# Sixteen-head attention block on one core: head pairs in a new order, and unsplit float32 scores

## The chip, the cores and the metric

The kernel runs on one core of one Trainium2 chip. The metric is the device time of one execution in microseconds (us). The engines are TensorE (PE in the profile; PEld is its weight load), VectorE (DVE), ScalarE (ACT), GpSimd (POOL) and SyncE (SP).

## The reference

One transformer block in float32, on x of 32 x 256 x 128. Cut to what matters:

```
def attention(x):                      # 16 heads of 64, DIM = 128
    h = silu(x @ W1.T + b1) @ W2.T + b2
    q, k, v = split(h @ Wg.T + bg, 3)  # each n x 1024, 16 heads of 64
    dots = q @ k.T * 64 ** -0.5        # per batch and head, 256 x 256
    dots = where(j >= i + 64, -inf, dots)
    return (softmax(dots) @ v, heads side by side) @ Wo.T + bo

x = x + attention(layernorm(x))
x = x + gelu(layernorm(x) @ w1 + b1) @ w2 + b2
```

## The kernel before

**Work and stages.** The 32 batch elements are worked in 16 groups of two (512 rows, `GROUP`). In a group the 16 heads make 8 pairs, and a pair with one batch element is a slot: 16 slots per group, `s = 2 * pair + b`. A slot has two heads (two row halves of the array for the scores, two column halves for the values) and two blocks of 128 queries; the mask leaves 192 keys for the first block and 256 for the second. After the 16 groups comes the feed-forward part in 16 steps (`f_steps`), which the change does not touch.

**Float32 out of float32r.** Most products are split: an operand is held as a high part and the remainder (`w_hi`, `w_lo`, both float32r), and `split_product` (L171) adds three products, high-high, high-low and low-high. The projections and, before, the scores (`scores`, L446) work so: for each block of queries three products `k_hi,q_hi`, `k_lo,q_hi`, `k_hi,q_lo`, each for the two heads. `q_hi` and `k_hi` are written by ScalarE (L640, L643), `q_lo` and `k_lo` by VectorE (L788), all from one PSUM bank `qk_ps`. The values (L489) and the transposes (L471) use unsplit float32; a float32 product of L489 shows as two records in the profile.

**The order of a slot.** Every engine has its order written out by hand in its `group`; semaphores tie them. On TensorE a slot `s` is (L495 to L516): the scores of `s`; the values of `s - 3`; one projection of `task_a(s)`, which is the keys' in even slots and the queries' in odd ones, for a pair one or two ahead; the transposes of the probabilities of `s - 2`; in odd slots one pair's share of the output projection (L173 to L175 with `o_hi`, `o_lo`); and in 12 of 16 slots one further step of `TASK_B`: a quarter of the values' projection (`v`), the transposes of the next group's input (`tx`), the products with W1 and W2 (`m1`, `m2`) or the transposes of the group before's result (`ty`).

**What follows a slot's scores.** VectorE adds the mask and takes row maxima from the two PSUM banks `s_ps` (`row_maxima`, L817, four instructions with a read of the accumulator each), writes `neg_max` (L824); ScalarE takes the exponentials with row sums (L631); VectorE inverts the sums (L829); GpSimd multiplies (L298). TensorE transposes the result into `t_ps` (L471), ScalarE and VectorE copy one bank each to `probs_t` (L662, L869). After the values, ScalarE adds the bias into `o_f32` (L622), GpSimd splits it into `o_hi` and `o_lo` (L309, L312). `s_ps` holds one slot, so the scores of `s` wait for `max_done` of slot `s - 1` (L452). `qk_ps` holds one projection, so a projection waits until the one before it has been copied out (`free`, L397).

**VectorE's order in a slot** (L873 on): row maxima, reciprocals of the slot before, the low part of queries or keys, `probs_t` copy, a step of `TASK_B`; and in single slots the layer norm's moments (`MOMENTS_AT`), the normalised input (`NORMAL_AT`, L805) and the pieces of silu, which is made of Exp, an addition, reciprocals (L861) and a product on GpSimd (L317).

**The start.** Before the first slot the first group's input is normalised, transposed, multiplied with W1, put through silu in halves (L917, L919), split, and multiplied with W2 (L173 with `s_hi`), while GpSimd makes the low parts of the weights (L349, L360).

Of the kernel before, what the change touches and what calls it, by code (L numbers as in the profile page):

```python
# [65 lines left out]
def preln_block(nc, x, w1t, w2t, wgt, wot, fw1, fw2, biases, out):  # L66
    ctx = ExitStack()
    with ctx:
# [9 lines left out]
        neg_b1 = sb("neg_b1", [P, 1])  # L78
# [23 lines left out]
        q_hi = sb("q_hi", [P, 2, GROUP], F32R)  # L102
        q_lo = sb("q_lo", [P, 2, GROUP], F32R)

        k_hi = sb("k_hi", [P, 2, GROUP], F32R)
        k_lo = sb("k_lo", [P, 2, GROUP], F32R)
        v = sb("v", [P, BLOCKS, HEADS * HEAD_DIM])
        o_f32 = sb("o_f32", [P, 2, SEQ])
# [37 lines left out]
        silu_step, s_ready = sem("silu_step"), sem("s_ready")  # L146
        silu0_step, s0_hi_ready = sem("silu0_step"), sem("s0_hi_ready")
        m2_done, h_hi_ready, h_ready = sem("m2_done"), sem("h_hi_ready"), sem("h_ready")
        q_done, q_hi_ready, q_ready = sem("q_done"), sem("q_hi_ready"), sem("q_ready")
        k_done, k_hi_ready, k_ready = sem("k_done"), sem("k_hi_ready"), sem("k_ready")  # L150
# [8 lines left out]
        o_read, y_ready, ty_done, x1_ready = sem("o_read"), sem("y_ready"), sem("ty_done"), sem("x1_ready")  # L159
# [27 lines left out]
        FIRST_K_PS, FIRST_Q1_PS, FIRST_V1_PS = o_ps, t_ps[0], pv_ps  # L187
# [9 lines left out]
        def task_a(s):  # L197

            kind, pair = ("q", (s + 3) // 2) if s % 2 else ("k", (s + 2) // 2)
            return kind, pair // PAIRS, pair % PAIRS  # L200
# [5 lines left out]
        def out_pair(s):  # L206


            if s % 2 == 0:
                return None  # L210
            pair = (s - 7) // 2
            return (0, pair) if pair >= 0 else (-1, pair + PAIRS)


        MOMENTS_AT, DEVIATIONS_AT, NORMAL_AT = 0, 1, 2
        F_MOMENTS_AT, F_DEVIATIONS_AT, F_NORMAL_AT = 5, 6, 7
        SILU_AT = {6: (0,), 7: (1, 2), 8: (3,)}
        SILU_START, SILU_PRODUCT, SILU_PARTS = 5, 9, 10
# [48 lines left out]
        def _(pool):  # L267
# [34 lines left out]
            def values_parts(g, s, pair, first):  # L302

                p, cols = s // 2 % 2, slice(s % 2 * SEQ, s % 2 * SEQ + SEQ)
                if not (first and s < 4):
                    pool.wait_ge(o_read, pair - 1)
# [89 lines left out]
        def _(pe):  # L396
# [49 lines left out]
            def scores(it, s, first):  # L446
# [4 lines left out]
                if not (first and s == 0):  # L451
                    pe.wait_ge(max_done, g * 2)  # L452
# [563 lines left out]
```

## Time and profile before

| | us |
|---|---|
| median of 3 runs | 1291.34 (1291.06 to 1291.96) |
| the profiled execution, device time | 1289.1 |
| its span in the trace | 1287.3 |
| granted TensorE clock, mean | 0.995 |
| busy: PE / PEld / DVE / ACT / POOL | 1253.4 / 922.8 / 1007.1 / 1053.8 / 876.7 |

The span runs from the first to the last instruction of the trace; the device time is 1.8 us longer. Busy time is the union of an engine's instructions; matmuls are pipelined, so that one's shown duration reaches into the next's, and the distance between two starts is what one costs.

### The profile page before, as it was taken

To read this page: it belongs to the slowest core of one execution; us is meant where nothing else is said; L and a number is where in the kernel's file an instruction comes from. 1 tells how busy PE (TensorE), PEld (TensorE's weight loads), DVE (VectorE), ACT (ScalarE), POOL (GpSimd) and SP (SyncE) were. 2 spreads that over 40 slices of the span, in tenths; PEclk is the share of its full clock that TensorE was granted. 3 is DMA by queue.
4 is the path that set the end of the run, shared out by engine and by line. 5 is a ranking of instruction groups with operands and counts; after the bars stand their busy time and mean duration, and the time that the engine had idled before them with its cause. 6 is when DMAs were issued, how large, how long until landed. Compare 5 with 4: busy or idle time off the path is not lost.

```text
span 1287.3 us, 33461 instructions
## 1 busy us (share of the span) xinstructions
PE 1253.4 (97%) x9460; PEld 922.8 (72%) x9460; DVE 1007.1 (78%) x3685; ACT 1053.8 (82%) x3159; POOL 876.7 (68%) x1692
## 2 busy tenths in 40 slices
PE   5999999999999999999999999999999999998998
PEld 2777777777777777777777777777777777775776
DVE  6877878787878778787878787787878787776996
ACT  2888888888888888888888888888888888886886
POOL 5576767667676767677676767676776767675563
PEclk8999999999999999999999999999999999999999
DMA  7000000000000000000000000000000000000111
GB/s 216 2 2 2 2 1 0 1 0 1 0 1 0 0 1 0 1 0 1 0 1 0 1 1 0 1 0 1 0 1 0 1 1 0 2 2 1 41 41 50
DMA packets 12419, 12.10 MB, mean 9 GB/s; under 512 B 544, under 2 KB 10016, under 8 KB 12192
## 3 DMA queue, kind: packets, MB, share of 16 engines
q1 hardware_dynamic: 12320, 11.16, 2.9%
q14 instruction: 83, 0.68, 0.2%
q8 instruction: 16, 0.26, 0.1%
HBM read 6.96 MB, written 4.19 MB: 9 GB/s over the span
## 4 chain that ended last, share of the span: by engine, by line
PE 89%; DVE 8%; issue 2%; ACT 0%; POOL 0%; DMA 0%; DVEq 0%; POOLq 0%; ACTq 0%
PE bank L489 18%; PE bank L459 18%; PE bank L471 17%; PE bank L173 14%; PE bank L175 10%; PE bank L174 10%; DVE xn L805 2%; DVE o_lo L787 1%; DVE stats L793 1%; DVE x_all L951 1%; PE bank L413 1%; DVE s_lo L787 1%; PE bank L435 1%; DVE xnt_lo L787 0%; DVE work L817 0%
## 5 line engine op out<-in xcount | busy, mean ns | idle before, releaser
L298 POOL TENSOR_SCALAR work<-work,inv_sum 128x192 f32<-128x192 f32 (+1 forms) x1024 | 446.3, 455 | 315.5 <-DVE inv_sum L829 315.4
L631 ACT ACTIVATE work<-work,neg_max 128x192 f32<-128x192 f32 (+1 forms) x1024 | 480.7, 475 | 0.0
L817 DVE CUSTOM_DVE_ANT_0 work<-bank,mask 128x192 f32<-128x192 f32 (+1 forms) x1024 | 335.6, 384 | 94.9 <-PE bank L459 75.4
L471 PE MATMUL bank<-ident,work 128*128 128x128 f32 x2048 | 265.2, 272 | 1.6 <-POOL work L298 1.4
L471 PEld LDWEIGHTS bank<-ident,work 128*128 128x128 f32 x2048 | 238.6, 140 | 37.7 <-POOL work L298 2.8
L489 PE MATMUL bank<-work,v 128*64 128x256 f32 (+1 forms) x2048 | 250.3, 365 | 7.6 <-issue 7.4
L312 POOL TENSOR_TENSOR o_lo<-o_f,o_hi 128x256 fp32r<-128x256 f32 x256 | 189.7, 741 | 21.3
L631 ACT ACTIVATION_READ_ACCUMULATOR work<-work,neg_max 128x1 f32 x1024 | 196.6, 192 | 0.0
L489 PEld LDWEIGHTS bank<-work,v 128*64 128x64 f32 x2048 | 126.2, 136 | 80.1 <-issue 11.9
L459 PE MATMUL bank<-k_hi,q_hi 64*128 64x192 f32 (+1 forms) x1024 | 168.5, 326 | 0.2 <-DVE row_max L817 0.2
L869 DVE COPY work<-bank 128x448 f32<-128x448 f32 x256 | 157.4, 615 | 1.8 <-PE bank L471 1.8
L459 PEld LDWEIGHTS bank<-k_hi,q_hi 64*128 64x128 f32 x1024 | 96.7, 185 | 83.9 <-issue 82.4
L646 ACT COPY v<-bank 128x512 f32<-128x512 f32 x128 | 75.2, 588 | 87.8 <-PE bank L175 87.8
L788 DVE SCALAR_TENSOR_TENSOR q_lo<-bank,bias,q_hi 128x512 fp32r<-128x512 f32 x128 | 95.7, 748 | 65.1 <-ACT q_hi L622 64.9
L622 ACT ACTIVATE o_f<-bank,bias 128x256 f32<-128x256 f32 x256 | 118.3, 462 | 31.3 <-PE bank L489 30.7
L459 PE MATMUL bank<-k_lo,q_hi 64*128 64x192 f32 (+1 forms) x1024 | 142.7, 275 | 0.0
L459 PE MATMUL bank<-k_hi,q_lo 64*128 64x192 f32 (+1 forms) x1024 | 142.7, 274 | 0.0
L788 DVE SCALAR_TENSOR_TENSOR k_lo<-bank,bias,k_hi 128x512 fp32r<-128x512 f32 x128 | 96.0, 750 | 58.6 <-ACT k_hi L622 57.5
L662 ACT COPY work<-bank 128x448 f32<-128x448 f32 x256 | 134.1, 524 | 1.7 <-PE bank L471 1.5
L173 PE MATMUL bank<-h_hi,w_hi 128*128 128x512 f32 x256 | 127.9, 500 | 0.3 <-DVE q_lo L788 0.2
L309 POOL TENSOR_SCALAR o_hi<-o_f 128x256 fp32r<-128x256 f32 x256 | 104.1, 406 | 6.1 <-ACT o_f L622 2.5
L622 ACT ACTIVATE k_hi<-bank,bias 128x512 fp32r<-128x512 f32 x128 | 87.2, 681 | 22.4 <-PE bank L175 22.4
(103 smaller groups left out, 2236.1 us busy)
## 6 DMA issues: line engine op xcount, KB each, us to landing
out<-x_all SPq DMA_DIRECT2D x16, 256.0 KB, 2.3
work<-in_wgt SPq DMA_DIRECT2D x1, 1536.0 KB, 6.6
x_all<-in_x SPq DMA_DIRECT2D x2, 256.0 KB, 4.9
late_raw<-in_wot SPq DMA_DIRECT2D x1, 512.0 KB, 7.7
late_raw<-in_fw SPq DMA_DIRECT2D x2, 256.0 KB, 7.8
work<-in_w1t SPq DMA_DIRECT2D x1, 64.0 KB, 2.5
work<-in_w2t SPq DMA_DIRECT2D x1, 64.0 KB, 2.9
bias<-in_biases SPq DMA_DIRECT2D x1, 16.0 KB, 2.6
```

The source lines that it names most:

```text
L173: eng.matmul(out_ap, w[0], a[0], start=first, stop=False)
L298: last = pool.tensor_scalar(a, a, inv_sum[:, s % 4, 2 * hd + i:2 * hd + i + 1], 1.0, ALU.mult, ALU.mult)
L312: pool.tensor_tensor(o_lo[:, p, cols], o_f32[:, s % 2, :], o_hi[:, p, cols].bitcast(F32), ALU.subtract).then_inc(o_ready, 1)
L459: last = pe.matmul(s_ps[hd][:, M_OFF[i]:M_OFF[i] + KEYS[i]], q[head, p % 2, queries], k[head, p % 2, keys], start=n == 0, stop=n == 2)
L471: last = pe.transpose(t_ps[hd][:, SEQ * n + P * i:SEQ * n + P * (i + 1)], probs[:, s % 4, hd, SEQ * i + P * j:SEQ * i + P * (j + 1)], iden ...
L489: last = pe.matmul(dst, v[:, 2 * b + j, head:head + HEAD_DIM], src, start=j == 0, stop=j == 1)
L622: return act.activation(dst, src, ACT.Identity, bias=bias[:, col:col + 1])
L631: last = act.activation(a, a, ACT.Exp, bias=neg_max[:, s % 4, n:n + 1], scale=SCALE, accum_out=row_sum[:, s % 4, n:n + 1])
L662: act.copy(probs_t[:, s % 2, 0, PT_FROM:], t_ps[0][:, PT_FROM:]).then_inc(pt_ready[0], 1)
L788: return dve.scalar_tensor_tensor(out=dst, in0=src, scalar=bias[:, col:col + 1], in1=hi.bitcast(F32), op0=ALU.add, op1=ALU.subtract)
L817: last = dve.tensor_tensor_reduce(out=probs[:, s % 4, hd, SEQ * i:SEQ * i + KEYS[i]], in0=s_ps[hd][:, M_OFF[i]:M_OFF[i] + KEYS[i]], in1=ma ...
L869: dve.tensor_copy(probs_t[:, s % 2, 1, PT_FROM:], t_ps[1][:, PT_FROM:]).then_inc(pt_ready[1], 1)
```

## The change

The 16 slots of a group become 8 units, one for each pair. A unit `u` on TensorE: the scores of batch element 0; the values of pair `u - 2` for both batch elements in one run; the scores of element 1; the keys' projection of the next pair; transposes of slot `2u - 2`; a step of `B_EARLY`; the queries' projection of the next pair; transposes of slot `2u - 1`; the output projection's share of pair `u - 2`; a step of `B_LATE`. Queries and keys are held as one float32 array each (`q_all`, `k_all`, one buffer): ScalarE writes the queries, VectorE the keys, and the scores are one float32 product per head and block where three float32r products stood. `o_f32` holds a pair, so ScalarE's bias and GpSimd's split are one instruction of 512 columns where two of 256 stood. Silu becomes `(tanh(z/2) + 1) * z/2`: Tanh on ScalarE, two VectorE instructions. The waits for `pv_done` before the copies to `probs_t`, and for `o_read` before the split on GpSimd, are gone; the output projection's last share counts `om_done`. The new line numbers are some lines lower than those of before (L442 for L459, L473 for L489, L454 for L471, L169 to L171 for L173 to L175, L813 for L817, L820 for L824, L831 for the copy of the keys, L859 for L869).

```diff
-        TASK_B = {0: ("v", 0, 2), 1: ("v", 0, 3), 2: ("v", 0, 4), 3: ("tx", 1, 0), 4: ("m1", 1, 0),
-                  6: ("v", 0, 5), 7: ("v", 0, 6), 8: ("v", 0, 7), 9: ("ty", -1, 0),
-                  12: ("m2", 1, 0), 14: ("v", 1, 0), 15: ("v", 1, 1)}
+        B_EARLY = {0: ("v", 0, 2), 1: ("v", 0, 3), 2: ("ty", -1, 0), 3: ("v", 0, 5), 4: ("v", 0, 6),
+                   5: ("v", 0, 7), 7: ("v", 1, 0)}
+        B_LATE = {1: ("tx", 1, 0), 2: ("v", 0, 4), 3: ("m1", 1, 0), 6: ("m2", 1, 0), 7: ("v", 1, 1)}
...
+        MOMENTS_AT, NORMAL_AT, SILU_AT = 0, 1, 4
...
                 for i in range(2):
                     queries = slice(b * SEQ + i * P, b * SEQ + (i + 1) * P)
                     keys = slice(b * SEQ, b * SEQ + KEYS[i])
-                    for n, (q, k) in enumerate(((q_hi, k_hi), (q_hi, k_lo), (q_lo, k_hi))):
-                        for hd in range(2):
-                            head = slice(hd * HEAD_DIM, (hd + 1) * HEAD_DIM)
-                            last = pe.matmul(s_ps[hd][:, M_OFF[i]:M_OFF[i] + KEYS[i]], q[head, p % 2, queries],
-                                             k[head, p % 2, keys], start=n == 0, stop=n == 2)
+                    for hd in range(2):
+                        head = slice(hd * HEAD_DIM, (hd + 1) * HEAD_DIM)
+                        last = pe.matmul(s_ps[hd][:, M_OFF[i]:M_OFF[i] + KEYS[i]], q_all[head, queries],
+                                         k_all[head, keys], start=True, stop=True)
...
+            def unit(it, u, first, last, prev):
+                scores(it, u, 0, first)
+                if not (first and u < 2):
+                    values(*pair_before(it, u, 2), first and u == 2)
+                scores(it, u, 1, first)
...
+                if more:
+                    free(("q", it, u))
+                    do(("k", *following))
+                if not (first and u == 0):
+                    before, p = pair_before(it, u, 1)
+                    transposes(before, 2 * p, first and u == 1)
+                if present(B_EARLY.get(u), first, last):
...
+                if more:
+                    free(("k", *following))
+                    do(("q", *following))
+                if not (first and u == 0):
+                    transposes(before, 2 * p + 1, False)
...
+                if not (first and u < 2):
+                    out_projection(*pair_before(it, u, 2), first)
+                if present(B_LATE.get(u), first, last):
...
-                    identity(q_hi[:, i % 2, :], ps[:, :], B_QKV + i).then_inc(q_hi_ready, 1)
+                    identity(q_all[:, :], ps[:, :], B_QKV + i).then_inc(q_ready, 1)
...
-                    low(k_lo[:, i % 2, :], ps[:, :], k_hi[:, i % 2, :], B_QKV + PAIRS + i).then_inc(k_ready, 1)
+                if kind == "k":
+                    dve.wait_ge(k_done, it * 8 + i + 1)
+                    dve.tensor_scalar(k_all[:, :], ps[:, :], bias[:, B_QKV + PAIRS + i:B_QKV + PAIRS + i + 1],
+                                      None, ALU.add).then_inc(k_ready, 1)
```

VectorE's order in a unit is: row maxima of `2u`; reciprocals of `2u - 1`; in single units the moments (0), the normalised input (1), the product of silu (4); row maxima of `2u + 1`; the keys' copy; the copy to `probs_t` of slot `2u - 2`; the step of `B_EARLY`; reciprocals of `2u`; the copy of slot `2u - 1`; the step of `B_LATE`. ScalarE's is: exponentials of `2u - 1`; `o_f32` of pair `u - 2`; the first head's exponentials of `2u`; a copy to `probs_t`; the second head's; `B_EARLY`; the queries' copy; a copy to `probs_t`; `B_LATE`.

TensorE, in the loop over the groups, slot 2 of before (`bank` is PSUM, `work` the probabilities or their transposes):

```order
L459 MATMUL bank<-k_hi,q_hi 128x192 x2
L459 MATMUL bank<-k_lo,q_hi 128x192 x2
L459 MATMUL bank<-k_hi,q_lo 128x192 x2
L459 MATMUL bank<-k_hi,q_hi 128x256 x2
L459 MATMUL bank<-k_lo,q_hi 128x256 x2
L459 MATMUL bank<-k_hi,q_lo 128x256 x2
L489 MATMUL bank<-work,v 64x256 x2
L489 MATMUL bank<-work,v 64x192 x2
L173 MATMUL bank<-h_hi,w_hi 128x512
L174 MATMUL bank<-h_lo,w_hi 128x512
L175 MATMUL bank<-h_hi,w_lo 128x512
L471 MATMUL bank<-ident,work 128x128 x8
```

The first half of a unit of the change on TensorE:

```order
L442 MATMUL bank<-k_all,q_all 128x192 x2
L442 MATMUL bank<-k_all,q_all 128x256 x2
L473 MATMUL bank<-work,v 64x256 x2
L473 MATMUL bank<-work,v 64x192 x2
L473 MATMUL bank<-work,v 64x256 x2
L473 MATMUL bank<-work,v 64x192 x2
L442 MATMUL bank<-k_all,q_all 128x192 x2
L442 MATMUL bank<-k_all,q_all 128x256 x2
L169 MATMUL bank<-h_hi,w_hi 128x512
L170 MATMUL bank<-h_lo,w_hi 128x512
L171 MATMUL bank<-h_hi,w_lo 128x512
L454 MATMUL bank<-ident,work 128x128 x8
```

Between one slot's scores and the next slot's there stands only the values' run now; before, the values, a projection, the transposes and mostly a further step stood there. The second half of the same unit on TensorE, where L169 with `w_hi,h_hi` is a step of `B_EARLY`, the next three the queries' projection and the last three the output projection:

```order
L169 MATMUL bank<-w_hi,h_hi 128x512
L170 MATMUL bank<-w_lo,h_hi 128x512
L171 MATMUL bank<-w_hi,h_lo 128x512
L169 MATMUL bank<-h_hi,w_hi 128x512
L170 MATMUL bank<-h_lo,w_hi 128x512
L171 MATMUL bank<-h_hi,w_lo 128x512
L454 MATMUL bank<-ident,work 128x128 x8
L169 MATMUL bank<-o_hi,w_hi 128x512
L170 MATMUL bank<-o_lo,w_hi 128x512
L171 MATMUL bank<-o_hi,w_lo 128x512
```

The two projections of a pair, which stood one slot apart, now have one run of transposes and at most one step between them, and the second overwrites the bank of the first. VectorE before, end of an even slot's row maxima and what follows (with the semaphores waited for):

```order
L817 ISA work,row_max<-bank,mask 128x256
L817 ISA row_max 128x1
L824 TENSOR_SCALAR neg_max<-row_max 128x4 [waits max_done]
L829 RECIPROCAL inv_sum<-row_sum 128x4 [waits exp_done]
L788 SCALAR_TENSOR_TENSOR k_lo<-bank,bias,k_hi 128x512 [waits k_hi_ready]
L869 COPY work<-bank 128x448 [waits pv_done,t_done]
```

and in the change, at the end of the row maxima of slot `2u + 1`:

```order
L813 ISA work,row_max<-bank,mask 128x256
L813 ISA row_max 128x1
L820 TENSOR_SCALAR neg_max<-row_max 128x4 [waits max_done]
L831 TENSOR_SCALAR k_all<-bank,bias 128x512 [waits k_done]
L859 COPY work<-bank 128x448 [waits t_done]
L825 RECIPROCAL inv_sum<-row_sum 128x4 [waits exp_done]
L859 COPY work<-bank 128x448 [waits t_done]
```

The keys' copy stands behind the row maxima of the scores that TensorE issued just ahead of the keys' projection, and both `probs_t` copies of a unit stand behind it.

## Rows read from the trace of the kernel before

**Rows 1.** The page: granted clock in 40 slices; chain that ended last, by engine.

```profile
PEclk8999999999999999999999999999999999999999
PE 89%; DVE 8%; issue 2%; ACT 0%; POOL 0%; DMA 0%; DVEq 0%; POOLq 0%; ACTq 0%
```

**Rows 2.** Windows of 71 us: busy time and instructions of each engine, PEclk.

```profile
387.00:458.00 71.00, 70.61 (x560) 52.12 (x558) 55.86 (x214) 59.80 (x188) 50.17 (x102) 1.00 0.00 1
```

**Rows 3.** Timeline, PE, slots 2 and 3: start us, length us, instructions.

```profile
605.25 0.35 PE L459 MATMUL bank<-k_hi,q_hi 64*128 64x192 f32 x2
605.44 0.27 PE L459 MATMUL bank<-k_lo,q_hi 64*128 64x192 f32 x2
605.55 0.28 PE L459 MATMUL bank<-k_hi,q_lo 64*128 64x192 f32 x2
...
605.92 0.29 PE L459 MATMUL bank<-k_hi,q_lo 64*128 64x256 f32 x2
606.14 0.98 PE L489 MATMUL bank<-work,v 128*64 128x256 f32 x8
607.05 0.50 PE L173 MATMUL bank<-h_hi,w_hi 128*128 128x512 f32 x1
...
607.63 0.40 PE L175 MATMUL bank<-h_hi,w_lo 128*128 128x512 f32 x1
607.86 1.04 PE L471 MATMUL bank<-ident,work 128*128 128x128 f32 x8
608.65 0.48 PE L173 MATMUL bank<-w_hi,h_hi 128*128 128x512 f32 x1
...
609.21 0.40 PE L175 MATMUL bank<-w_hi,h_lo 128*128 128x512 f32 x1
609.53 0.35 PE L459 MATMUL bank<-k_hi,q_hi 64*128 64x192 f32 x2
...
612.92 0.48 PE L173 MATMUL bank<-o_hi,w_hi 128*128 128x512 f32 x1
...
613.71 0.60 PE L413 MATMUL bank<-ident,xn 128*128 128x128 f32 x4
```

**Rows 4.** Timeline of all engines, first group, from a score to its row maxima.

```profile
36.05 0.74 DVE L788 SCALAR_TENSOR_TENSOR k_lo<-bank,bias,k_hi 128x512 fp32r<-128x512 f32 x1
...
36.73 0.31 PE L459 MATMUL bank<-k_hi,q_lo 64*128 64x256 f32 x2
...
36.97 0.19 PEld L173 LDWEIGHTS bank<-h_hi,w_hi 128*128 128x128 f32 x1
...
37.24 0.36 DVE L817 CUSTOM_DVE_ANT_0 work<-bank,mask 128x192 f32<-128x192 f32 x1 [0.44 <-PE bank L459]
...
38.48 0.08 DVE L817 DVE_READ_ACCUMULATOR2_ANT row_max<- 128x1 f32 x1
38.60 0.17 DVE L824 TENSOR_SCALAR neg_max<-row_max 128x4 f32<-128x4 f32 x1
38.68 0.17 DVE L829 RECIPROCAL inv_sum<-row_sum 128x4 f32<-128x4 f32 x1
```

**Rows 5.** Groups by form, 300 to 1140 us: count | busy us, mean ns.

```profile
L852 DVE TENSOR_SCALAR z<-bank,bias 128x512 f32<-128x512 f32 x11 | 8.2, 743 | 0.0
```

**Rows 6.** Timeline, DVE: the moments of one group, then its normalised input.

```profile
600.73 0.86 DVE L793 BATCH_NORM_STATS2 stats<-x_all 128x6 f32 x4
601.74 0.38 DVE L798 BATCH_NORM_AGGREGATE mean_var<-stats 128x2 f32<-128x6 f32 x4 [0.15 <-DVE stats L793]
602.19 0.36 DVE L817 CUSTOM_DVE_ANT_0 work<-bank,mask 128x192 f32<-128x192 f32 x1
...
609.98 1.91 DVE L805 TENSOR_SCALAR xn<-x_all,mean_var,rstd 128x128 f32 x4
```

**Rows 7.** Timeline of all engines, the start.

```profile
21.25 5.05 DVE L787 TENSOR_TENSOR s_lo<-z,s_hi 128x256 fp32r<-128x256 f32 x2
...
26.35 0.80 PE L173 MATMUL bank<-s_hi,w_hi 128*128 128x512 f32 x1 [9.79 <-DVE s_lo L787]
```

More of the change, by code:

```diff
@@ L300, in normalise, with values_parts @@
                 last.then_inc(norm_done, 1)
[L302 to L306, printed above, removed]
-                pool.wait_ge(o_f32_ready, g + 1)
+            def values_parts(pair, p):
+                pool.wait_ge(o_f32_ready, pair + 1)
                 pool.sem_inc(pool_passed, 1)
-                pool.tensor_scalar(o_hi[:, p, cols], o_f32[:, s % 2, :], 1.0, 1.0, ALU.mult,
+                pool.tensor_scalar(o_hi[:, p % 2, :], o_f32[:, :], 1.0, 1.0, ALU.mult,
@@ L345, in _ @@
+            def group(it, first=False, last=False):
+                for u in range(PAIRS):
+                    unit(it, u, first, last)
             inverse_deviations(0, mv_ready, rstd_step, rstd_ready)
@@ new lines, in values @@
+                    pe.wait_ge(pt_ready[hd], pair * 2 + 2)
+                pe.wait_ge(v_ready, it * 8 + p // 4 * 4 + 4)
+                if not (first and p == 0):
+                    pe.wait_ge(o_f32_ready, pair)
+                for b in range(2):
+                    for j in range(2):
+                        for hd in (j, 1 - j):
+                            head = (2 * p + hd) * HEAD_DIM
+                            dst = pv_ps[hd * HEAD_DIM:(hd + 1) * HEAD_DIM, b * SEQ + PT_FROM * j:(b + 1) * SEQ]
+                            src = probs_t[:, b, hd, (SEQ, PT_FROM)[j]:(2 * SEQ, SEQ)[j]]
+                            last = pe.matmul(dst, v[:, 2 * b + j, head:head + HEAD_DIM], src,
+                                             start=j == 0, stop=j == 1)
@@ L517, in group @@
+            def group(it, first=False, last=False):
+                prev = ("v", it, 1)
+                for u in range(PAIRS):
+                    prev = unit(it, u, first, last, prev)
                 return prev
@@ L545, in _ @@
             prev = group(end, last=True)
-            transposes(end, SLOTS - 2, False)
             def f_transpose_x(c):
@@ L622, in identity, with exponentials @@
                 return act.activation(dst, src, ACT.Identity, bias=bias[:, col:col + 1])
-            def exponentials(g, s, first):
+            def exponentials(g, s, heads=(0, 1)):
                 act.wait_ge(neg_ready, g + 1)
-                for hd in range(2):
+                for hd in heads:
                     for i in range(2):
@@ L693, in _ @@
+            def group(it, first=False, last=False):
+                for u in range(PAIRS):
+                    unit(it, u, first, last)
             act.wait_ge(consts_ready, 2)
@@ L701, in _ @@
             act.copy(w_hi[:, W_V:W_O], w_raw[:, W_V:W_O]).then_inc(wg_hi_ready, 1)
-            for half in range(2):
-                cols = slice(half * SEQ, half * SEQ + SEQ)
-                act.wait_ge(silu0_step, 2 * half + 2)
-                act.copy(s_hi[:, cols], z1[:, cols]).then_inc(s0_hi_ready, 1)
+            act.wait_ge(silu_ready, 1)
+            act.copy(s_hi[:, :], z1[:, :]).then_inc(s_hi_ready, 1)
             evacuate(("m2", 0, 0))
@@ L903, in _ @@
+            def group(it, first=False, last=False):
+                for u in range(PAIRS):
+                    unit(it, u, first, last)
             dve.wait_ge(x_in, 16)
```

366 lines of the change are left out of this document (158 added, 208 removed).

## The prediction

> **What bounds the kernel now.** I read the page first: the chain that ended last is TensorE for 89% and the granted clock stands at the full level in all but the first slice [rows 1]. Then a table of windows: in a stretch of 71.0 us, which holds one group (558 of its records by the code, 560 counted), TensorE is busy 70.6 us, VectorE 55.9, ScalarE 59.8, GpSimd 50.2 [rows 2]. So TensorE never waits, and what a wait costs it is paid in full, 16 groups long. Last the timeline of TensorE over two slots [rows 3]: the distance between starts is the price of a step. Scores cost 606.14 - 605.25 = 0.89, the values' run 607.05 - 606.14 = 0.91, a projection behind it 0.81, eight transposes 0.79, a projection or output share behind transposes 0.79 (613.71 - 612.92). A product that follows another at the same tiling costs 0.23 (607.86 - 607.63), and 0.32 when scores come next (609.53 - 609.21).
>
> **TensorE's own work, with nothing waiting, per pair.**
> *Values.* Two float32 blocks of 256 and 192 columns. 0.91 is well met by 448 columns x 4 / 2.4 GHz = 0.75, with the two heads side by side, and 0.16 for entering and leaving the column halves. Two runs become one: 1.66 for 1.82, **-0.16**.
> *Scores.* Before: three products of 192 at a pitch of 0.11, the first with 0.19, and 0.22 from the last start to the values [rows 3]. Float32 in row halves is not in the trace. Its nearest row is the values' run, float32 in column halves with the same columns: 0.75. Entering costs 0.19 less the 0.08 that 192 columns stream, 0.11; leaving 0.22 less the 0.107 of 256 columns, say 0.10. That makes 0.96 for 0.89, **+0.14** for two. The lower bound is one column per cycle in each of the two records (0.37 + 0.21 = 0.58), the upper one no overlap of the two heads (1.49 + 0.21 = 1.70). I take 0.96, since the value rows fit at the same columns; both bounds stand below as rivals.
> *Turns.* Scores followed a projection-like step twice per pair, now once (the second scores follow the values): **-0.09**. The queries' product saves its exposed weight load only if it need not wait, and it will wait: nothing.
> Sum -0.11 per pair, x 128 = **-14 us**.
>
> Here a rule weighs against the change. By the value rows float32 streams four times per column, and the pitch of 0.11 for 192 columns shows that the three float32r products were not at their 0.08. The Trainium skill, FP8 and Floating Point Precision, section TensorE Precision Notes, has true float32 make four passes through the array. Scaled by four thirds of three products, the score would cost 1.19 and the sum be 77 us worse on scores where the rows give +18; the trace agrees with the four passes, not with the scaling.
>
> **The wait of the queries' projection.** It overwrites `qk_ps`, so it waits for VectorE's copy of the keys, which stands behind the row maxima of the second scores. I count from the end E of the last score product. VectorE starts 0.20 later (36.73 + 0.31 to 37.24), reaches `neg_max` 1.36 after that, the next instruction 0.08 on [rows 4]. The keys' copy is like the addition from PSUM of 512 columns, 0.74 [rows 5]; TensorE loads 0.18 after such an end (36.05 + 0.74 to 36.97) [rows 4]. Sum: E + 2.56. TensorE has the keys' projection starting at E - 0.07 (a 256-column pass shows its 0.21 and a tail of 0.17, and the next step starts 0.10 after its 0.21), then 0.81, transposes 0.79 and an early step of 0.79: E + 2.32. **Wait 0.24** in units 3, 4, 5, 7 and nominally 0, 1. In unit 2 the early step is four transposes (0.44): 0.59. Unit 6 has none: 1.03.
> VectorE is late for the second maxima where something stands between the two. The scores' ends are 1.66 + 0.96 = 2.62 apart. VectorE needs 0.20 + 1.36 + 0.08 + 0.09 = 1.73 for the first, and the moments about 1.3 (600.73 to 602.12, less overlap) or the normalised input 1.9 [rows 6]: late by 0.2 and 0.8 against 2.82. So unit 0 waits 0.46, unit 1 1.05. Silu's 0.67 in unit 4 fits. Sum per group: 0.46 + 1.05 + 0.59 + 1.03 + 4 x 0.24 = **4.1 us**.
>
> **The wait of the second scores.** They need both banks read. VectorE has read them at E + 0.20 + 1.32 + 0.05 = E + 1.57, and TensorE comes out of the values at E - 0.07 + 1.66 = E + 1.59: no wait, by a hair. After `tx`, `m1` or `m2` as late step (units 1, 3, 6) ScalarE's copy and VectorE's half (0.7 + 0.03 + 0.66) end about 0.25 after the point where the maxima could start: **0.6 us** per group together.
> Waits: 4.7 x 16 = **+75 us**.
>
> **What else moves.** ScalarE loses the keys' copy and one entry to `o_f32` per pair, VectorE the reciprocals of silu, GpSimd the product of silu: all beside TensorE, worth nothing. The queries' copy has transposes and the output share, 1.58 us, as cover; if ScalarE came over 0.8 late there, the next scores would wait. The copies to `probs_t` have output share and scores, 1.7 us. Tanh adds no table load: the order has two in both kernels. No DMA moves.
> *The start.* The two `s_lo` of 256 columns took 5.05 us beside GpSimd's weights and TensorE waited 9.79 us for them [rows 7]. The shorter silu brings them ahead of GpSimd's long last instruction: **-6 us**, bounds 0 and -9.8.
>
> **Sum** against the profiled execution: 1289.1 - 14 + 75 - 6 = 1344. The median of the runs is 2.2 above it: **1346 us**, 4% slower. The loss is the price of two short cycles through VectorE that the slots' order had kept apart.
>
> **Rivals.**
> *The waits don't come* (the other side). The place is the queries' projection; the mechanism, that VectorE has the keys' copy done by E + 2.14, because maxima and copy run faster with less beside them on the engine. It would give 1346 - 75 = 1271. It decides from waits under 1.2 us per group (20 us in all) instead of 4.7. For it: TensorE's margin is missed by 0.24 only. Against it: maxima and copy are single instructions with steady rows [rows 4, 5], and units 1 and 6 alone cost 2.
> *Row halves don't overlap in float32.* +0.75 on 256 scores, 192 us, less some 28 of VectorE's lateness: 1510. For it: no row shows this form. Against: float32r row halves and float32 column halves both overlap [rows 3].
> *Float32 passes stream once.* -0.37 on 256 scores is -96; VectorE's lateness grows by 0.37 in five units (+30), and the shorter last pass lets TensorE arrive 0.09 earlier at both waits (+23): 1303. Even then slower. The value rows speak against it.
> *The clock.* If waits of up to 1.05 us brought the granted clock to 1.2 GHz for a twentieth of the loop, streams there double: +58, 1404. Against: the transposes and values before kept it full, and TensorE stays busy for over nine tenths.
> That the scores aren't shorter at all, though three products became one, is part of the forecast.
>
> **How the numbers follow.** Forecast 0.79; waits don't come 0.05; no overlap 0.07; one stream 0.05; clock 0.04. A tenth of a microsecond on either chain through VectorE is worth 13 us at each of the two waits, 26 together; the float32 entry 0.08 to 0.17 gives -8 to +15, the start +6 or -4. All at once they would reach 1308 to 1393; as they hardly come together, the forecast's own range is 1315 to 1388. To hold eight in ten it also takes in the one-stream case at 1303: **1300 to 1390**. What stays outside is the first rival, the missing overlap and the clock (0.16), and the forecast's thin ends. A measurement of this kernel tells 0.2% (2.6 us) from no change. Only the first rival is on the faster side: faster 0.04, within 0.2% 0.02, slower 0.94.
>
> **What the profile would show.** Scores: two starts of the form float32, 64 rows, about 0.96 to the next step; 1.7 or 0.6 would be the rivals. Values 1.66. Idle TensorE before the projection that reads `h_hi` as the second of a unit, released by VectorE's `k_all`, 128 times (less the start), mean about 0.5, longest in units 1 and 6; idle before the second scores released by `row_max` in three units of eight. Group period 74.5 for 71.0. Granted clock full. First product with `s_hi` near 20 us for 26.35. The prediction is wrong if the waits' sum is under 40 or over 110 us, or if another releaser (queries on ScalarE, `probs_t`, GpSimd) shows over 10 us.

## The result: 4.0% slower, and the profile after

The changed kernel takes 1342.72 us (median of four runs, 1342.33 to 1343.11) where the kernel before took 1291.34: a ratio of 1.0397, 95% interval 1.0379 to 1.0415. The forecast was 1346 in a range of 1300 to 1390. The span of the profiled execution is 1340.5 us for 1287.3, 53.2 more.

The page of the kernel after: busy time, granted clock, and the chain that ended last by engine, to be held against [rows 1].

```profile
PE 1266.0 (94%) x8436; PEld 904.8 (67%) x8436; DVE 856.9 (64%) x3492; ACT 974.6 (73%) x2902; POOL 812.9 (61%) x1421
...
PEclk9899999999999999999999999999999999998999
...
PE 63%; DVE 27%; issue 8%; ACT 1%; POOL 1%; DVEq 1%; DMA 0%; SPq 0%; POOLq 0%; ACTq 0%
```

TensorE's part of the chain fell from 89% to 63% and VectorE's rose from 8% to 27%, though VectorE is busy for 857 us where it was busy for 1007. Less work, and more of it on the path: this is what a wait on a lightly loaded engine looks like. The view of waits for 300 to 1140 us names it (engine, line, releaser: us in total, times, longest):

```profile
PEld bank L169 <- DVE k_all L831: 65.2, 91, 1.8
...
PEld bank L442 <- DVE row_max L813: 31.8, 90, 0.5
```

The totals hold time in which a weight load would have lain hidden anyway, so I take the waits from distances between starts. The timeline of an ordinary unit (unit 3 of a group), from the second scores to the queries' product:

```profile
576.01 1.03 PE L442 MATMUL bank<-k_all,q_all 64*128 64x192 f32 x8
...
576.97 0.50 PE L169 MATMUL bank<-h_hi,w_hi 128*128 128x512 f32 x1
577.24 0.36 DVE L813 CUSTOM_DVE_ANT_0 work<-bank,mask 128x192 f32<-128x192 f32 x1 [1.00 <-PE bank L442]
...
577.77 1.03 PE L454 MATMUL bank<-ident,work 128*128 128x128 f32 x8
...
578.56 0.48 PE L169 MATMUL bank<-w_hi,h_hi 128*128 128x512 f32 x1
578.61 0.17 DVE L820 TENSOR_SCALAR neg_max<-row_max 128x4 f32<-128x4 f32 x1
578.71 0.75 DVE L831 TENSOR_SCALAR k_all<-bank,bias 128x512 f32<-128x512 f32 x1
...
579.52 0.19 PEld L169 LDWEIGHTS bank<-h_hi,w_hi 128*128 128x128 f32 x1 [0.45 <-DVE k_all L831]
```

The scores cost 0.96 (576.97 - 576.01), the keys' product 0.80, the transposes 0.79. TensorE's own work fills 3.33 us up to the queries' product (3.34 where nothing waits, in e1 below); the product stands at 3.51. The keys' copy ran from 578.71 to 579.46, and the load followed 0.06 later. The wait is 0.17.

Where the 53.2 us lie: the first scores start 7.7 us earlier (25.60 for 33.33); the first group takes 74.0 for 65.5, +8.5; each of the 14 groups of the loop 74.21 for 71.03, together +44.5; the last group 66.8 for 64.1, +2.7; and what follows the last score 135.2 for 130.0, +5.2. Of these 5.2 about 1.5 are the pace of the feed-forward steps, which differs between executions (last section).

### The profile page after: what moved, and what is told of

It reads as the page before. It is cut to its first block, busy times and chain, and to the rows that moved or that the text cites. A ratio compares the mean times of both kernels' runs of the same rounds, so it can differ in the third digit from the quotient of the medians.

```text
span 1340.5 us, 29967 instructions
## 1 busy us (share of the span) xinstructions
PE 1266.0 (94%) x8436; PEld 904.8 (67%) x8436; DVE 856.9 (64%) x3492; ACT 974.6 (73%) x2902; POOL 812.9 (61%) x1421
## 4 chain that ended last, share of the span: by engine, by line
PE 63%; DVE 27%; issue 8%; ACT 1%; POOL 1%; DVEq 1%; DMA 0%; SPq 0%; POOLq 0%; ACTq 0%
PE bank L442 16%; DVE work L813 12%; PE bank L454 11%; PE bank L169 11%; PE bank L473 8%; PE bank L171 8%; PE bank L170 8%; DVE k_all L831 4%; DVE xn L801 3%; DVE stats L789 1%; DVE o_lo L783 1%; DVE row_max L813 1%; DVE neg_max L820 1%; DVE x_all L941 1%; DVE mean_var L794 1%
## 5 line engine op out<-in xcount | busy, mean ns | idle before, releaser
L813 DVE CUSTOM_DVE_ANT_0 work<-bank,mask 128x192 f32<-128x192 f32 (+1 forms) x1024 | 338.6, 387 | 212.9 <-PE bank L442 200.6
L442 PE MATMUL bank<-k_all,q_all 64*128 64x192 f32 (+1 forms) x2048 | 264.7, 377 | 10.8 <-DVE row_max L813 9.6
L454 PE MATMUL bank<-ident,work 128*128 128x128 f32 x2048 | 265.4, 272 | 0.6 <-DVE work L859 0.4
L454 PEld LDWEIGHTS bank<-ident,work 128*128 128x128 f32 x2048 | 239.2, 140 | 36.2 <-DVE work L859 0.6
L859 DVE COPY work<-bank 128x448 f32<-128x448 f32 x256 | 158.4, 619 | 156.9 <-PE bank L454 156.9
L442 PEld LDWEIGHTS bank<-k_all,q_all 64*128 64x128 f32 x2048 | 161.7, 187 | 94.0 <-issue 53.4
L473 PE MATMUL bank<-work,v 128*64 128x256 f32 (+1 forms) x2048 | 222.0, 359 | 0.0
L473 PEld LDWEIGHTS bank<-work,v 128*64 128x64 f32 x2048 | 135.7, 136 | 84.2 <-issue 37.8
L301 POOL TENSOR_TENSOR o_lo<-o_f,o_hi 128x512 fp32r<-128x512 f32 x128 | 164.2, 1283 | 10.7
L169 PE MATMUL bank<-h_hi,w_hi 128*128 128x512 f32 x256 | 128.4, 502 | 41.9 <-DVE k_all L831 39.5
L615 ACT ACTIVATE o_f<-bank,bias 128x512 f32<-128x512 f32 x128 | 88.0, 687 | 79.0 <-PE bank L473 76.1
L169 PEld LDWEIGHTS bank<-h_hi,w_hi 128*128 128x128 f32 x256 | 48.0, 187 | 134.4 <-DVE k_all L831 90.4
L615 ACT ACTIVATE q_all<-bank,bias 128x512 f32<-128x512 f32 x128 | 88.0, 687 | 64.8 <-PE bank L171 64.5
L170 PE MATMUL bank<-h_lo,w_hi 128*128 128x512 f32 x256 | 101.8, 398 | 0.0
L171 PE MATMUL bank<-h_hi,w_lo 128*128 128x512 f32 x256 | 101.5, 396 | 0.0
L831 DVE TENSOR_SCALAR k_all<-bank,bias 128x512 f32<-128x512 f32 x128 | 95.7, 748 | 1.8 <-PE bank L171 1.8
L169 PE MATMUL bank<-o_hi,w_hi 128*128 128x512 f32 x192 | 89.9, 468 | 4.4 <-POOL o_lo L301 2.1
```

The lines of the kernel that those rows point to most:

```text
L169: eng.matmul(out_ap, w[0], a[0], start=first, stop=False)
L170: eng.matmul(out_ap, w[0], a[1], start=False, stop=False)
L171: return eng.matmul(out_ap, w[1], a[0], start=False, stop=last)
L301: pool.tensor_tensor(o_lo[:, p % 2, :], o_f32[:, :], o_hi[:, p % 2, :].bitcast(F32), ALU.subtract).then_inc(o_ready, 1)
L442: last = pe.matmul(s_ps[hd][:, M_OFF[i]:M_OFF[i] + KEYS[i]], q_all[head, queries], k_all[head, keys], start=True, stop=True)
L454: last = pe.transpose(t_ps[hd][:, SEQ * n + P * i:SEQ * n + P * (i + 1)], probs[:, s % 4, hd, SEQ * i + P * j:SEQ * i + P * (j + 1)], iden ...
```

## The experiments

All were timed in three rounds, beside the kernel before on the same chip (1292.4, 1292.3 and 1292.0 us for the three batches). My theory: TensorE loses its time at the queries' product, since the bank that it overwrites is copied out by a VectorE that first has to do the row maxima of the second scores; the float32 scores themselves cost little. Rivals: the float32 scores carry the loss; some other part of the new order does; or the waits would come back elsewhere once one is removed.

**e1: the keys' copy, and the first copy to `probs_t`, ahead of the second row maxima** (VectorE's `unit`).

```diff
-                row_maxima(n * 2 + 1, 2 * u + 1, first)
                 more = not (last and u == PAIRS - 1)
...
                     evacuate(("k", *ahead))
                 if not (first and u == 0):
                     probs_t_out(n * 2 - 2, 0)
+                row_maxima(n * 2 + 1, 2 * u + 1, first)
```

> VectorE's keys' copy and its first copy to probs_t stand ahead of the second row maxima; nothing else moves. Theory (the loss is TensorE waiting for the keys' copy behind the maxima): the waits before the queries' projection, 4.1 us per group in the changed kernel's trace, go but for some 0.2, so 1342.7 - 62 = 1281 us, faster than the kernel before at 1291. Rival 1 (the loss lies in TensorE's own work, float32 scores and tile turns): 1343 as it is. Rival 2 (the maxima, now about 2 us later, make exponentials, sums and transposes late): half of the gain goes, about 1310, with idle time released by GpSimd or ScalarE.

Measured: 1276.18 us (1275.49 to 1277.56), ratio 0.9879 [0.9863, 0.9896]. The loop's group went from 74.21 to 70.07. The timeline of one unit:

```profile
605.83 1.03 PE L442 MATMUL bank<-k_all,q_all 64*128 64x192 f32 x8
...
607.60 1.03 PE L454 MATMUL bank<-ident,work 128*128 128x128 f32 x8
607.79 0.75 DVE L831 TENSOR_SCALAR k_all<-bank,bias 128x512 f32<-128x512 f32 x1 [1.74 <-PE bank L171]
...
608.82 0.48 PE L169 MATMUL bank<-h_hi,w_hi 128*128 128x512 f32 x1
...
609.21 0.35 DVE L813 CUSTOM_DVE_ANT_0 work<-bank,mask 128x192 f32<-128x192 f32 x1
```

VectorE now waits 1.74 us for the keys' product and copies at once; the bank is free at 608.54, before TensorE wants it. The row maxima start 3.4 us after their scores where they started 1.2 after, and nobody waits for them. The gain is 66.5 us where 62 were expected: 58.0 in the loop's 14 groups, 5.4 in the first group, 3.6 in the last, 0.7 behind the last score, less 1.4 by later first scores. In unit 6 a wait of 0.22 for the keys is left. Moving two copies turned a loss of 51 us into a gain of 16: the loss hangs on what stands ahead of the keys' copy.

**e4: the new order alone**, with queries and keys split and three products per block as before (single buffers; ScalarE writes `q_hi`, `k_hi`, VectorE `q_lo`, `k_lo`).

```diff
-                        last = pe.matmul(..., q_all[head, queries], k_all[head, keys], start=True, stop=True)
+                    for n, (q, k) in enumerate(((q_hi, k_hi), (q_hi, k_lo), (q_lo, k_hi))):
+                        for hd in range(2):
+                            last = pe.matmul(..., q[head, queries], k[head, keys], start=n == 0, stop=n == 2)
```

> The changed kernel's order with the scores split as before: high parts of keys and queries from ScalarE, low parts from VectorE at the same places in its order. Theory: the order carries nearly the whole loss. TensorE has 18 us less in the scores; the keys' low part stands behind the maxima like the copy did, and as the second scores end 0.07 earlier the wait grows by about as much in each unit, so 1333 to 1343 us. Rival (float32 scores are the loss): 1291 to 1300.

Measured: 1343.8 us (1343.27 to 1344.82), ratio 1.0402 [1.0385, 1.042], 0.8 over the expected range. Without the float32 scores the loss is whole. (The shorter silu and the joined `o_f32` are in e4 too; no run takes them out by themselves.) What the scores give back per group, 1.1 us, is taken by waits that grow: 0.54 at the queries' product, 0.22 at the second scores, 0.46 at the next unit's, mostly for `q_lo`.

**e3: the float32 scores alone**, in the order before; ScalarE writes `q_all` and `k_all`, in two buffers each, and VectorE's two low parts fall away.

```diff
-                    for n, (q, k) in enumerate(((q_hi, k_hi), (q_hi, k_lo), (q_lo, k_hi))):
+                    for hd in range(2):
...
-                    dve.wait_ge(k_hi_ready, it * 8 + i + 1)
-                    low(k_lo[:, i % 2, :], ps[:, :], k_hi[:, i % 2, :], B_QKV + PAIRS + i).then_inc(k_ready, 1)
```

> The kernel before with the order of its slots, but queries and keys as one float32 array each, double buffered, written by ScalarE alone, and one float32 product where three float32r ones stood. Theory: TensorE never waits there, so the score step's 0.96 for 0.89 us shows in full: 256 x 0.07 = +18, 1309 us. Rival (four passes for three products cost four thirds): 256 x 0.30 = +77, 1368. Rival (VectorE's relief shortens something): 1291 or less.

Measured: 1300.49 us (1300.38 to 1300.66), ratio 1.0065 [1.0049, 1.0082]. The scores of a slot cost 0.957 for 0.889, +0.068 on 256, 17.5 us, as forecast. Against it stands a gain that I had not seen: in the kernel before the values' run waited once per group, in slot 11, 0.66 us behind the last score product where 0.21 is the rule. The rows of before, all engines:

```profile
572.76 0.69 ACT L622 ACTIVATE k_hi<-bank,bias 128x512 fp32r<-128x512 f32 x1 [0.40 <-PE bank L175]
...
573.49 0.75 DVE L788 SCALAR_TENSOR_TENSOR k_lo<-bank,bias,k_hi 128x512 fp32r<-128x512 f32 x1 [0.75 <-ACT k_hi L622]
...
574.15 0.61 DVE L869 COPY work<-bank 128x448 f32<-128x448 f32 x1
574.21 0.28 PE L459 MATMUL bank<-k_hi,q_lo 64*128 64x256 f32 x2
...
574.84 0.66 PEld L489 LDWEIGHTS bank<-work,v 128*64 128x64 f32 x8 [0.56 <-issue]
574.87 0.94 PE L489 MATMUL bank<-work,v 128*64 128x256 f32 x7 [0.38 <-issue]
```

The profile names only "issue", but the rows show what was waited for: the values need VectorE's copy to `probs_t`, which ends at 574.76, and their weight load starts 0.08 later. It starts 0.07 behind that copy in all 14 groups of the loop, while the values of the other slots find the copy done for 0.24 us and more. The copy is late because it stands behind `k_lo`, which stands behind `k_hi`, and slot 10 ahead of it is the one slot with neither an output share nor a further step as cover. Without `k_lo` on VectorE the copy is done 0.22 us ahead of the load, and the wait is gone, here and in the changed kernel. It costs 0.45 in each of the 14 groups, 6.4 us, and 8.7 with five more of its size in the first and last group. The net is 8.8 by this count and 8.1 by the medians; the loop's group is 71.63 for 71.03. I had expected twice that, with no gain against the score term; the rival (VectorE's relief shortens something) held for this part. The scaled rule of the prediction (four thirds of three products, 1.19 a score) would have given 77 us; it is out.

**e6: the chain lengthened.** A copy of 256 columns that nobody reads stands ahead of the keys' copy on VectorE, all else as in the change.

```diff
                     dve.wait_ge(k_done, it * 8 + i + 1)
+                    dve.tensor_scalar(k_spare[:, :], ps[:, 0:SEQ], bias[...], None, ALU.add)
                     dve.tensor_scalar(k_all[:, :], ps[:, :], bias[...], None, ALU.add).then_inc(k_ready, 1)
```

> The changed kernel with an extra copy of 256 columns of the keys' bank into a spare array just ahead of the keys' copy on VectorE; its result is not used. Theory: that copy costs about 0.39 us (0.66 for 512 columns, less the half's streaming) and lies on the path in every unit: 128 x 0.39 = +50, 1393 us. Rival (VectorE's order is covered): 1343.

Measured: 1393.79 us (1390.79 to 1396.46), ratio 1.0787 [1.0765, 1.0809]; the loop's group 77.47. That is 0.41 us per unit more than in the change, for a copy that shows 0.48 and overlaps its neighbour: what VectorE does there is paid in full.

**e2: the cover filled evenly.** Unit 6 gets an early step and unit 2 a longer one.

```diff
-        B_EARLY = {..., 2: ("ty", -1, 0), ..., 5: ("v", 0, 7), 7: ("v", 1, 0)}
-        B_LATE = {1: ("tx", 1, 0), 2: ("v", 0, 4), 3: ("m1", 1, 0), ...}
+        B_EARLY = {..., 2: ("v", 0, 4), ..., 5: ("v", 0, 7), 6: ("ty", -1, 0), 7: ("v", 1, 0)}
+        B_LATE = {1: ("tx", 1, 0), 3: ("m1", 1, 0), ...}
```

> The changed kernel with two steps moved: the late step of unit 2 (a quarter of the values' projection) becomes its early one, and the transposes of the group before's result, early in unit 2, become early in unit 6, which had none. Theory (a wait is the chain through VectorE less what TensorE has between the two projections): unit 2 has a step of three products instead of four transposes, 0.34 us more cover, unit 6 has 0.44 more; 0.78 us less waiting per group, 1342.7 - 12.5 = 1330 us. Rival (VectorE is late however TensorE is filled): 1343.

Measured: 1332.3 us (1328.36 to 1334.43), ratio 1.0318 [1.0301, 1.0335]; the loop's group takes 73.53 for 74.21, 0.68 of the forecast 0.78 less. Steps between the two projections are cover, as forecast.

**e8: a shorter hold of VectorE.** After the first result, the surprise was unit 0, where TensorE waited 1.50 us and not 0.46. All engines of the changed kernel there:

```profile
550.38 1.28 POOL L301 TENSOR_TENSOR o_lo<-o_f,o_hi 128x512 fp32r<-128x512 f32 x1
...
550.50 1.19 DVE L820 TENSOR_SCALAR neg_max<-row_max 128x4 f32<-128x4 f32 x1
...
551.60 0.74 DVE L831 TENSOR_SCALAR k_all<-bank,bias 128x512 f32<-128x512 f32 x1
...
552.39 0.19 PEld L169 LDWEIGHTS bank<-h_hi,w_hi 128*128 128x128 f32 x1 [1.78 <-DVE k_all L831]
```

`neg_max`, four elements wide, took 1.19 us for 0.17: it ended when GpSimd's subtraction did (551.69 and 551.66). If it is held by that instruction, four short ones should let it through.

```diff
-                pool.tensor_tensor(o_lo[:, p % 2, :], o_f32[:, :], ..., ALU.subtract).then_inc(o_ready, 1)
+                for c in range(4):
+                    cols = slice(c * P, c * P + P)
+                    last = pool.tensor_tensor(o_lo[:, p % 2, cols], o_f32[:, cols], ..., ALU.subtract)
+                last.then_inc(o_ready, 1)
```

> The changed kernel with GpSimd's subtraction for the low part of the values (512 columns, 1.28 us) in four pieces of 128 columns. In unit 0 VectorE's neg_max took 1.19 us instead of 0.17 and ended as GpSimd's subtraction ended. Theory (VectorE's instruction is held until GpSimd's ends): with pieces of some 0.4 us it is held 0.4 at most, the wait of unit 0 falls by about 0.75 us, 15 x 0.75 = 11: 1332 us. Rival (neg_max is long there for a reason of VectorE's own): 1343.

Measured: 1332.25 us (1331.17 to 1332.43), ratio 1.0313 [1.0295, 1.033]. The same place:

```profile
546.28 0.87 POOL L303 TENSOR_TENSOR o_lo<-o_f,o_hi 128x128 fp32r<-128x128 f32 x2
546.39 0.37 DVE L823 TENSOR_SCALAR neg_max<-row_max 128x4 f32<-128x4 f32 x1
546.68 0.74 DVE L834 TENSOR_SCALAR k_all<-bank,bias 128x512 f32<-128x512 f32 x1
```

`neg_max` passes after the first piece, and unit 0's queries' product stands 4.02 us behind the second scores for 4.84.

**e5: e1 and e2 together.**

> e1_copy_first with the two steps moved as in e2_fill_unit6. Theory: with the copy ahead of the maxima, unit 6 waits 0.2 us for the keys and unit 2 a little for the residual's addition; both go, 16 x 0.3 = 5 us: 1271. Rival: as no wait of size is left there, 1276.

Measured: 1271.58 us (1271.02 to 1271.87), ratio 0.9842 [0.9825, 0.9858]; the loop's group 69.83.

**e9: e5 and e8 together.**

> The version with the keys' copy ahead and the moved steps (1271.6 us), and GpSimd's subtraction for o_lo in four pieces of 128 columns. Theory: the pieces paid 10 us in the change only because they let neg_max, and with it the keys' copy behind it, come 1 us earlier in unit 0; with the copy ahead of the maxima nothing of the chain stands behind neg_max, so the pieces pay nothing: 1271.6, within 2 us, and the group stays at 69.8. Rival: shorter holds of VectorE pay by themselves: 1262.

Measured: 1280.12 us (1278.48 to 1281.17), ratio 0.9907 [0.989, 0.9924]. Theory and rival were both wrong: the pieces cost 8.5 us. GpSimd and TensorE in unit 5, in e9:

```profile
637.64 1.71 POOL L303 TENSOR_TENSOR o_lo<-o_f,o_hi 128x128 fp32r<-128x128 f32 x4
...
639.40 0.50 PE L169 MATMUL bank<-o_hi,w_hi 128*128 128x512 f32 x1
```

and in e5:

```profile
633.65 1.29 POOL L301 TENSOR_TENSOR o_lo<-o_f,o_hi 128x512 fp32r<-128x512 f32 x1
...
635.23 0.48 PE L169 MATMUL bank<-o_hi,w_hi 128*128 128x512 f32 x1
```

Four pieces take 1.71 us for 1.29. With the wait ahead of it gone, the output projection comes soon enough to wait for them: it stands 1.76 behind the subtraction's start, and 1.58 in e5. That is 0.22 us per group, 3 in the loop. Another 2.9 lie in the first group, whose first 20 us had a granted clock of 0.74 for 0.91, and 2.9 behind the last score, of which about 1.4 are the slower pace of the feed-forward steps, 6.99 us for 6.83. I don't know whether the pieces caused the rest of these two.

**e7: e1 with split scores** (e4's edit and e1's).

> e4_order_alone (split scores in the new order) with VectorE's keys' low part and first probs_t copy ahead of the second maxima. It tells what the unsplit float32 is worth once the order is mended. From the start of the second scores: keys' projection done at 1.95, high part on ScalarE 0.69, low part 0.75 with 0.03 between, so 3.45 where TensorE could go on at 3.27: a wait of 0.2 to 0.4 per unit, 26 to 50 us, less 256 x 0.06 = 16 for the scores: 1276 + 10 to 34, about 1298 us. Rival (unsplit scores only cost): 1260.

Measured: 1324.02 us (1322.87 to 1325.41), ratio 1.0252 [1.0235, 1.0269], 26 us over what I expected. Its timeline says why:

```profile
606.49 0.39 PE L173 MATMUL bank<-h_hi,w_lo 128*128 128x512 f32 x1
...
606.92 0.69 ACT L618 ACTIVATE k_hi<-bank,bias 128x512 fp32r<-128x512 f32 x1 [0.46 <-PE bank L173]
...
607.64 0.75 DVE L790 SCALAR_TENSOR_TENSOR k_lo<-bank,bias,k_hi 128x512 fp32r<-128x512 f32 x1 [2.37 <-ACT k_hi L618]
...
608.45 0.50 PE L171 MATMUL bank<-h_hi,w_hi 128*128 128x512 f32 x1
...
609.44 0.69 ACT L618 ACTIVATE q_hi<-bank,bias 128x512 fp32r<-128x512 f32 x1
...
610.36 0.72 DVE L790 SCALAR_TENSOR_TENSOR q_lo<-bank,bias,q_hi 128x512 fp32r<-128x512 f32 x1
```

The split form needs two copies one behind the other: `k_hi` and `k_lo` take 1.47 us where `k_all` took 0.75, so the queries' product stands 3.40 to 3.57 behind the second scores whatever TensorE has ready. That is 1.63 us per group over e1. Then `q_lo` stands behind `q_hi` and behind the row maxima (they end at 610.37), so that the next scores wait 0.30 in units 0, 4 and 5, which have no late step. The queries' product, which now waits in every unit, shows its weight load again (0.80 to the transposes for 0.69). With both the next scores come 1.53 us per group later behind that product than in e1. The cheaper score products give back 0.32. Sum 2.84; the groups are 72.90 and 70.07. So of e4's loss of 52 us only 20 go with VectorE's new order: the split form has a chain of its own there.

**e11: e7 with e2's steps.**

> The new order with split scores and the copies ahead of the maxima (1324.0 us), with the quarter of the values' projection of unit 2 taken early and the transposes of the result in unit 6's early place. Theory: in the split form the queries' product stands 3.40 us behind the second scores whatever TensorE has to do before it, because two copies, ScalarE's high part and VectorE's low part, stand one behind the other; so only units 2 and 6, where TensorE has 3.00 and 2.55 us of work, gain: 0.34 and 0.44 us, 0.78 x 16 = 12 us: 1312, range 1308 to 1316. The wait of the next scores for the low part of the queries stays. Rival: the loss against the float32 version lies elsewhere: 1324, or under 1300.

Measured: 1318.38 us (1316.58 to 1320.41), ratio 1.0205 [1.0185, 1.0224]: 5.6 gained, 12 expected. The queries' product does stand at 3.40 to 3.57 in all units, as expected. But behind the queries' product of unit 2 the late step had hidden a wait of 0.30 for `q_lo`, and without it that wait shows: 2.77 us to the next scores, as in the other units without a late step, where e5 has 2.37 (0.10 of the difference is the weight load). So half of the gain turned into the wait next in line.

**e10: the keys' copy alone ahead** of the maxima, the copy to `probs_t` left behind them.

> The change with the keys' copy alone ahead of the second row maxima; the copy to probs_t of the even slot stays behind them. Theory: the queries' product waits no more (it stands at 3.34 us behind the second scores, or less), but the next copy is late in its place: it starts behind the maxima at about 4.27 us from the second scores and ends at 4.88, and the second half of the odd slot's transposes, which overwrites its bank, is due at 4.53 in six units (wait 0.4), at 4.2 in unit 2 (0.75) and 3.95 in unit 6 (1.0). Sum 4.1 us per group, 66 in all over the 1276.2 of the version with both copies ahead: 1341, range 1325 to 1350, the waits at the transposes released by VectorE's copy. Rival: the wait hung on the keys' copy alone: 1276.

Measured: 1334.21 us (1332.74 to 1334.86), ratio 1.0324 [1.0307, 1.0341]. The waits of this kernel, 300 to 1140 us:

```profile
PEld bank L454 <- DVE work L859: 46.7, 92, 0.9
```

The queries' product is on time, and the next transposes wait in its stead, 3.54 us per group over e1 (4.1 expected). Two copies are due before the maxima are, not one.

**e12: VectorE's part of the late steps of units 1, 3 and 6 behind the next row maxima**, on top of e5.

```diff
+                if u - 1 in DEFERRED and present(B_LATE[u - 1], first, last):
+                    evacuate(at_group(B_LATE[u - 1], it))
...
-                if present(B_LATE.get(u), first, last):
+                if u not in DEFERRED and present(B_LATE.get(u), first, last):
```

> The version with the keys' copy ahead and the moved steps (1271.6 us), and VectorE's part of the late steps of units 1, 3 and 6 put behind the first row maxima of the next unit. Theory: in these units the second scores start 2.71, 2.87 and 2.87 us behind the first, 2.62 in the others, because the maxima of the first scores come late behind that step; ahead of it they are in time, and 0.59 us per group go: 1271.6 - 9 = 1262, range 1260 to 1265, with 2.62 in all eight units. Rival: the late step then makes the keys' copy late and the time comes back as a wait at the queries' product: 1270 or more.

Measured: 1264.79 us (1263.61 to 1266.13), ratio 0.9792 [0.9776, 0.9809]. The second scores stand 2.62 behind the first in all eight units, and the group takes 69.28 for 69.83. This version is the fastest of all, 2.1% under the kernel before: the new order, with float32 scores, does pay, once VectorE's order follows what TensorE wants first.

## Why it came out so, by the prediction's own steps

**Right, and by the mechanism named.** TensorE's own work: the values' run 1.664 (forecast 1.66), the scores 0.957 (0.96), entering and turns as forecast. The wait of the queries' projection: forecast 4.1 us per group, measured 4.13. The wait of the second scores: 0.59 (0.6), in the units behind the late steps named (2, 4 and 7). The group 74.2 (74.5 in the list of signs; the prediction's own terms give 71.0 - 0.9 + 4.7 = 74.8). The start: the product with `s_hi` at 19.27 for 26.35, -7.1 (forecast -6, near 20), as the one `s_lo` of 512 columns took 2.07 us:

```profile
17.15 2.07 DVE L783 TENSOR_TENSOR s_lo<-z,s_hi 128x512 fp32r<-128x512 f32 x1 [0.68 <-ACT s_hi L702]
...
19.27 0.50 PE L169 MATMUL bank<-s_hi,w_hi 128*128 128x512 f32 x1 [3.40 <-DVE s_lo L783]
```

**Wrong within that sum: how the 4.1 us are spread.** Two terms missed by a lot and in opposite directions.

| unit | 0 | 1 | 2 | 3 | 4 | 5 | 6 | 7 |
|---|---|---|---|---|---|---|---|---|
| forecast wait | 0.46 | 1.05 | 0.59 | 0.24 | 0.24 | 0.24 | 1.03 | 0.24 |
| measured | 1.50 | 0.28 | 0.51 | 0.17 | 0.38 | 0.16 | 0.95 | 0.18 |

In unit 0 I had `neg_max` at 0.17, from [rows 4], and called its rows steady; GpSimd's subtraction held it for 1.19 (e8 shows it). The trace of the kernel before had held ones too, some 0.6 us in slots 2 and 11 of each group, one of them within the stretch of [rows 3]:

```profile
607.72 0.73 POOL L312 TENSOR_TENSOR o_lo<-o_f,o_hi 128x256 fp32r<-128x256 f32 x1
607.78 0.70 DVE L824 TENSOR_SCALAR neg_max<-row_max 128x4 f32<-128x4 f32 x1
```

Unit 4 has a little of the same, beside the other half of GpSimd's split, which e8 does not cut (its wait stays at 0.38 there). The changed kernel:

```profile
587.93 0.61 POOL L298 TENSOR_SCALAR o_hi<-o_f 128x512 fp32r<-128x512 f32 x1
...
588.14 0.42 DVE L820 TENSOR_SCALAR neg_max<-row_max 128x4 f32<-128x4 f32 x1
```

In unit 1 I had the normalised input at 1.91 [rows 6], where GpSimd's split ran beside it (610.48 to 611.81); in the changed kernel, with no GpSimd subtraction beside it, it took 1.31 (557.62 to 558.93). That the split is what made the longer one long is not tested. The rest is the restart of TensorE behind the copy, taken as 0.18 from one row [rows 4] and in fact 0.05 or 0.06. The sum was met to 0.03 because the two big misses, 1.04 too little and 0.77 too much, nearly cancel: that is luck.

**Missed altogether.** The wait of 0.45 for `probs_t` once per group that the kernel before had and the changed one has not (-6 us over the loop). "So TensorE never waits" was wrong by it: it is the 0.4 us that [rows 2] leave idle. The loop's +3.18 per group is 4.72 of waits, less this 0.45, less 1.09 of TensorE's own work as the rest (0.88 forecast). And the edges: I priced all 16 groups alike, at 3.8 us each. The loop's 14 came to 3.2; the first group cost 8.5 and the part behind the last score 5.2. There the cover is thin, since in the first two units no values and no output share stand between the scores, and the clock fell. Windows of the kernel after: a loop group, the first 20 us of group 0, and ten of the passage to the feed-forward part (columns as in [rows 2]):

```profile
395.00:469.20 74.20, 71.16 (x498) 50.81 (x495) 46.68 (x201) 54.96 (x174) 46.05 (x85) 1.00 0.00 0
25.60:45.60 20.00, 14.90 (x85) 10.41 (x86) 10.89 (x49) 11.04 (x36) 6.79 (x15) 0.83 0.01 2
1225.30:1235.30 10.00, 8.10 (x28) 6.04 (x29) 6.67 (x19) 5.11 (x10) 2.64 (x4) 0.67 0.01 2
```

and of the kernel before, at the same two places:

```profile
33.30:53.30 20.00, 19.52 (x155) 14.23 (x155) 16.97 (x71) 17.70 (x56) 10.43 (x22) 1.00 0.01 2
1177.30:1187.30 10.00, 9.30 (x41) 6.77 (x42) 8.00 (x20) 7.30 (x13) 3.22 (x4) 1.00 0.01 2
```

A mean of 0.83 is a third of the 20 us at 1.2 GHz. What it costs can be judged from e2, whose first 20 us had the full clock: its first group took 71.2 us for 74.0, 2.8 less, of which its loop groups explain 0.7; about 2 us. So the clock did fall, but not where the rival had it: never in the loop, where TensorE waits up to 1.5 us at a time and the clock stays at 1.00. That the idle time brought it down at the edges is not shown: in the same 20 us e1 and e2 had TensorE busy for 15.49 and 14.79 us and a clock of 1.00.

**The other rivals.** The waits came. The two heads' float32 row halves do overlap. A float32 pass costs what the value rows had it cost. That 1346 stands 3 us from 1343 is helped by the edges, whose excess makes up for what the loop fell short.

**In the experiments** I was wrong four times, each time in what comes next: in e3 the copy that came earlier with the low parts gone, in e7 the second copy of a split operand, in e9 the reader of what GpSimd now delivered later, in e11 the wait for `q_lo` that a moved step had covered. None of the four changes the cause of the loss, which e1, e4, e6 and e10 pin from four sides.

## What to carry to other kernels

When an order is rewritten for TensorE, the orders of the engines that hand its banks back must be rewritten with it: rank what VectorE has to do at each point by when TensorE next needs the bank, and put what has slack (here row maxima, harmless 2.2 us later) last. For each bank that is written twice in short order, count the reader's whole queue against TensorE's work in between, also in the unit that has an optional step less. And count a split operand as two copies in series: unsplit float32 scores, which by themselves cost 0.7%, are what made the short chain of e1 possible.

## What the runs showed of the hardware

**A four-element instruction held for 1.19 us.** VectorE's `neg_max`, which reads and writes SBUF, waits inside its own duration until GpSimd's instruction ends: the two-input subtraction (551.69 and 551.66), and in unit 4 the one-input `o_hi` (588.56 and 588.54). The row maxima and the keys' copy, which read PSUM, kept their 0.35 and 0.74 beside the same subtraction: in e1 the row maxima at 609.21 during the `o_lo` of 608.66 to 609.95, in the change the keys' copy at 588.47 during the one of 588.62 to 589.90. The Trainium skill, SBUF — State Buffer, section Terms, says of the port pair that VectorE and GpSimd share that it is exclusive and held for the full instruction, and that "the loser **fully blocks**"; the trace agrees, 1.19 us in one piece and 0.37 with pieces of 0.43.

**Float32 scores in row halves.** Two heads of 64 rows side by side: 0.957 us for 448 columns, 0.21 from start to start for 256 columns. Three float32r products of the same blocks cost 0.889. The price of float32 was 8%, not the 33% of the scaled rule: the short float32r products of 192 columns stand 0.11 apart, while 512 columns take 0.23 [rows 3].

**"Issue" can be a wait.** The 0.45 us that the values' run waited once per group in the kernel before stand under "issue" in the profile. The rows of e3's section show VectorE's copy behind them: the weight load starts 0.07 us after its end each time.

**Two paces of one and the same loop.** The feed-forward steps, which no kernel here touches, took 6.83 us each in the profiled execution before and in that of e5 but for one, 6.99 in those of the change, e9 and e12, and both in e1 and e3; over ten steps in a row that is some 1.5 us. A difference of that size says nothing of an edit.
